# Layer 2 of a graph network: segment sums as a chain over tiles of 128 edges, and two sets of gathers moved to earlier stages

## What was changed

`GroupSums` in layer 2 gives way to a new class `TileSums`: one product `S` and one carry product `Q` for each tile, eight products a group for fourteen, and four copies of 128 x 64 (`keep`) for one. The order of the work on TensorE, ScalarE and VectorE is rewritten around it; the copy of the messages moves from VectorE to ScalarE; the identity is added to the self weight once, and one addition a group goes. The weight rows are gathered during layer 1, and three of four groups' aggregates during batch norm, which leaves 48 gathers to layer 2.

```diff
--- before.py
+++ after.py
@@ -296,6 +296,74 @@
...
+class TileSums:
+    def __init__(self, makers, dst_rows, dst_col, prev_last, width):
+        sb, psum, sem, ring = makers
...
+        self.kept = sb("run_kept", [P, 2, J, width])
+        self.sums = psum("run_sums", 2)
...
+    def select(self, eng, g, slot, turn, which=(0, 1)):
+        eng.wait_ge(self.loaded[slot], 16 * turn + 16)
+        tile = self.dst_tile[:, slot, :].rearrange("p (j c) -> p j c", j=J)
+        for i in which:
+            to, col = ((self.S, self.dst_col), (self.Q, self.prev_last))[i]
+            eng.tensor_tensor(to[:, slot], tile, cols(col, g * J, J).unsqueeze(2).to_broadcast([P, J, P]),
+                              ALU.is_equal).then_inc(self.selected, 1)
+    def add(self, eng, g, slot, j, message):
+        t = g * J + j
+        if j == 0:
+            eng.wait_ge(self.selected, 2 * g + 2)
+        if t >= 2:
+            eng.wait_ge(self.copied, t)
+        eng.matmul(self.sums[:, j % 2, 0:self.width], self.S[:, slot, j, :], message, start=True, stop=False)
+    def carry(self, eng, g, slot, j):
+        eng.wait_ge(self.copied, g * J + j + 1)
+        last = self.kept[:, slot, j - 1, :] if j else self.kept[:, 1 - slot, J - 1, :]
+        eng.matmul(self.sums[:, j % 2, 0:self.width], self.Q[:, slot, j, :], last, start=False, stop=True)\
+            .then_inc(self.summed, 1)
+    def keep(self, eng, g, slot, j):
+        eng.wait_ge(self.summed, g * J + j + 1)
+        if j == 0:
+            eng.wait_ge(self.read, g + 1)
+        eng.tensor_copy(self.kept[:, slot, j, :], self.sums[:, j % 2, 0:self.width]).then_inc(self.copied, 1)
+    def means(self, eng, g, slot, to, weight_col):
+        eng.wait_ge(self.copied, g * J + J + 1)
+        eng.tensor_tensor(to, self.kept[:, slot], cols(weight_col, g * J, J).unsqueeze(2).to_broadcast([P, J, self.width]),
+                          ALU.mult).then_inc(self.read, 1)
...
@@ -1259,6 +1327,9 @@
         statD = keep("statD", [P, (D_GROUPS + 1) * 6])
+        W_TILES = R_TILES // 2
+        rel_W = keep("rel_W", [P, W_TILES, OUT])
+        weight_rows = rel_weights.rearrange("r i o -> (r i) o")
...
@@ -1350,9 +1421,18 @@
                                                bass.IndirectOffsetOnAxis(ap=idx[:, slot, j:j + 1], axis=0))\
                             .then_inc(gathered[slot], 16)
+                def weights(n):
+                    eng.indirect_dma_start(rel_W[:, n, :], None, weight_rows,
+                                           bass.IndirectOffsetOnAxis(ap=weight_row[:, n:n + 1], axis=0))\
+                        .then_inc(w_got, 16)
                 gather(0, 0, 0)
                 gather(1, 1, 0)
-                loop_from(eng, 2, E_GROUPS, 2, gather)
+                for h in range(2, E_GROUPS):
+                    gather(h, h % 2, h // 2)
+                    for n in range((h - 2) * W_TILES // (E_GROUPS - 2), (h - 1) * W_TILES // (E_GROUPS - 2)):
+                        weights(n)
+                eng.wait_ge(w_got, 16 * W_TILES)
             @block.tensor
             def _(eng):
@@ -1490,10 +1570,8 @@
-        PRE = range(0, E_GROUPS, 2)
+        PRE = [g for g in range(E_GROUPS) if g % RING < 3]
         early = ExitStack()
-        rel_W = keep("rel_W", [P, R_TILES // 2, OUT])
-        weight_rows = rel_weights.rearrange("r i o -> (r i) o")
         A_pre = early.enter_context(nc.sbuf_tensor("A_pre", [P, len(PRE) * J, HID], F32))
         with ExitStack() as ctx:
             sb, psum, sem, ring = makers = tools(nc, ctx, "bn1")
...
@@ -1550,17 +1628,12 @@
             @block.gpsimd
             def _(eng):
-                for n in range(R_TILES // 2):
-                    eng.indirect_dma_start(rel_W[:, n, :], None, weight_rows,
-                                           bass.IndirectOffsetOnAxis(ap=weight_row[:, n:n + 1], axis=0))\
-                        .then_inc(w_got, 16)
                 for k, g in enumerate(PRE):
                     for j in range(J):
                         t = g * J + j
                         eng.indirect_dma_start(A_pre[:, k * J + j, :], None, agg1,
                                                bass.IndirectOffsetOnAxis(ap=slot_idx[:, t:t + 1], axis=0))\
                             .then_inc(a_got, 16)
-                eng.wait_ge(w_got, 16 * (R_TILES // 2))
                 eng.wait_ge(a_got, 16 * len(PRE) * J)
...
-            runs = GroupSums(makers, dst_rows, dst_col, prev_last, OUT)
+            runs = TileSums(makers, dst_rows, dst_col, prev_last, OUT)
...
-                    h, slot = 2 * k + 1, k % RING
+                    h, slot = RING * k + RING - 1, k % RING
...
-                    if h % 2 and h // 2 + RING < ODD:
-                        gather(h // 2 + RING)
+                    if h % RING == RING - 1 and h // RING + RING < REST:
+                        gather(h // RING + RING)
                     if has(h + 2):
                         put_slots(h + 2)
...
                 def turn_rows(g):
-                    k = g // 2
-                    if g % 2:
+                    k, own = g // RING, g % RING == RING - 1
+                    if own:
                         eng.wait_ge(gathered[k % RING], 16 * J * (k // RING) + 16 * J)
                     eng.wait_ge(c_A, g + 1)
                     for j in range(J):
-                        rows = A[:, k % RING, j, :] if g % 2 else A_pre[:, k * J + j, :]
+                        rows = A[:, k % RING, j, :] if own else A_pre[:, (g - k) * J + j, :]
                         ins = eng.transpose(pA[:, j * P:(j + 1) * P], rows, ident[:])
                     ins.then_inc(s_A, 1)
@@ -2084,7 +2157,10 @@
                 def own(g):
                     eng.wait_ge(c_T, g + 2)
-                    eng.wait_ge(c_Y, g + 1)
+                    if g == 0:
+                        eng.wait_ge(s_own, 1)
+                    else:
+                        eng.wait_ge(s_y, g)
...
                 third(0)
-                for g in range(E_GROUPS + 3):
-                    if has(g + 1):
-                        turn_rows(g + 1)
+                turn_rows(1)
+                for g in range(E_GROUPS + 2):
+                    two = g % 2
                     if has(g):
                         eng.wait_ge(c_O, g + 2)
-                        runs.add(eng, g, g % 2, lambda i: msg[:, g % 2, i, :])
+                        runs.add(eng, g, two, 0, msg[:, two, 0, :])
+                        runs.add(eng, g, two, 1, msg[:, two, 1, :])
+                        runs.carry(eng, g, two, 0)
+                    if has(g + 1):
+                        second(g + 1)
+                    if has(g):
+                        runs.carry(eng, g, two, 1)
+                        runs.add(eng, g, two, 2, msg[:, two, 2, :])
                     if has(g - 2):
                         turn_x1(g - 2)
                     if has(g + 1):
-                        second(g + 1)
+                        third_t(g + 1)
                     if has(g):
-                        runs.carry(eng, g, g % 2)
-                    if has(g + 1):
-                        third_t(g + 1)
+                        runs.carry(eng, g, two, 2)
+                        runs.add(eng, g, two, 3, msg[:, two, 3, :])
                     if has(g - 2):
                         own(g - 2)
+                    if has(g):
+                        runs.carry(eng, g, two, 3)
                     if has(g + 1):
                         third(g + 1)
+                    if has(g + 2):
+                        turn_rows(g + 2)
             @block.scalar
             def _(eng):
                 eng.sem_inc(c_A, 1)
                 eng.sem_inc(c_relu, 1)
                 eng.sem_inc(c_T, 1)
+                eng.sem_inc(c_O, 1)
+                def copy_message(g):
+                    eng.wait_ge(s_O, g + 1)
+                    eng.activation(msg[:, g % 2], pO[:].rearrange("p (j f) -> p j f", j=J)[:, :, 0:OUT], ACT.Copy)\
+                        .then_inc(c_O, 1)
                 def load_t(h):
                     slot = h % RING
...
                 copy(0)
                 relu_t(0)
                 relu(0)
-                for g in range(E_GROUPS + 3):
+                relu_t(1)
+                copy_message(0)
+                copy(1)
+                for g in range(E_GROUPS + 2):
                     if has(g + 1):
-                        copy(g + 1)
-                        relu_t(g + 1)
+                        relu(g + 1)
+                    if has(g + 2):
+                        relu_t(g + 2)
+                    if has(g - 2):
+                        copy_x1(g - 2)
                     if has(g - 1):
                         root(g - 1)
-                    if has(g - 2):
-                        copy_x1(g - 2)
+                        normalize(g - 1)
                     if has(g + 1):
-                        relu(g + 1)
-                    if has(g - 1):
-                        normalize(g - 1)
```

(101 more changed lines are left out.)

## The computation

```python
def sage_conv(x, src, dst, Wl, Wr, b):            # 100,000 nodes, 25,000 edges sorted by dst
    agg = jax.ops.segment_sum(x[src], dst, num_segments=n)
    deg = jax.ops.segment_sum(jnp.ones((src.shape[0],), x.dtype), dst, num_segments=n)
    agg = agg / jnp.clip(deg, 1.0)[:, None]
    return agg @ Wl.T + x @ Wr.T + b

# first network: 64 -> 128 -> 128 -> 64
h = relu(batchnorm(sage_conv(x, src, dst, Wl0, Wr0, b0), g0, be0));  res = h
h = relu(batchnorm(sage_conv(h, src, dst, Wl1, Wr1, b1), g1, be1)) + res
x = layernorm(x + sage_conv(h, src, dst, Wl2, Wr2, b2))

# second network: 32 edge types, each with a 64 x 64 weight
out = sum over edges e of (x[src[e]] @ rel_weight[edge_type[e]]) into row dst[e]
out = out / max(in_degree, 1) + x @ self_weight + bias
x = layernorm(x + out)
```

## Where the time went without the edit

| | before |
|---|---|
| median of 3 runs | 2900.63 us (2894.53 to 2905.24) |
| profiled execution, its own time | 2900.67 us |
| its span | 2899.0 us |
| granted TensorE clock, mean | 0.958 |
| busy share of the span | TensorE 91%, weight load 72%, VectorE 64%, ScalarE 51%, GpSimd 59% |
| layer 2's transposes of the first and of the last group start at | 1469.2 us and 1860.4 us |

### Its profile

How to read it: one execution, slowest core, us unless ns; L and a number is a source line. 1 busy time by engine, 2 the same in 40 slices (tenths; PEclk the granted TensorE clock), 3 DMA queues, 4 the chain that set the end, 5 groups by cost and what they waited for, 6 DMA issues and landing times. The chain is left out here.

```text
span 2899.0 us, 58588 instructions
## 1 busy us (share of the span) xinstructions
PE 2632.8 (91%) x15525; PEld 2074.4 (72%) x15525; DVE 1868.1 (64%) x6542; ACT 1472.4 (51%) x5646; POOL 1712.8 (59%) x1824
## 2 busy tenths in 40 slices
PE   2898999879999999899969999899999999999991
PEld 0786878766777777444458888777777788888891
DVE  2556556654555555233368888778888878888870
ACT  0111112115555555444424444479999997777730
POOL 0777757744333332677657777554444427777776
PEclk9999999989999999999989999999999999999955
DMA  4675758654545544578757777544444454443330
GB/s 152 182 220 150 220 151 217 185 168 143 148 151 148 152 149 140 171 211 234 226 184 231 231 229 232 156 114 116 116 114 116 113 97 113 120 120 109 100 96 21
DMA packets 488097, 452.58 MB, mean 156 GB/s; under 512 B 167578, under 2 KB 381561, under 8 KB 486931
## 3 DMA queue, kind: packets, MB, share of 16 engines
q1 hardware_dynamic: 316593, 287.04, 33.1%
q10 hardware_dynamic: 116448, 101.58, 11.4%
q0 software_dynamic: 54848, 61.56, 10.0%
HBM read 287.20 MB, written 163.96 MB: 156 GB/s over the span
## 5 line engine op out<-in xcount | busy, mean ns | idle before, releaser
L2368 POOL DMA_INDIRECT tail_A<-agg,tail_ue x228 | 220.0, 965 | 250.6 <-DMA tail_ue<-u_by_rel 178.9
L1349 POOL DMA_INDIRECT layer_Z<-agg,layer_idx x196 | 187.6, 957 | 302.1 <-DMA layer_Z<-x_src 253.4
L875 ACT ACTIVATE sums_xT<-sums_pRel,b_pair 128x256 f32<-128x256 f32 x196 | 92.8, 474 | 476.8 <-PE sums_pRel L939 464.9
L1469 DVE BATCH_NORM_STATS2 statD<-layer_pH 128x512 f32 (+1 forms) x196 | 136.7, 697 | 238.7 <-PE layer_pH L1371 238.7
L1781 PEld LDWEIGHTS tail_pU<-U_h,tail_dh 128*128 128x128 f32 x1568 | 236.3, 191 | 20.5
L858 POOL DMA_INDIRECT sums_Z<-in_x,sums_dst_i x196 | 201.1, 1026 | 81.4 <-issue 61.5
L2380 POOL DMA_INDIRECT tail_M<-msg_by_rel,rel_pos x196 | 187.5, 956 | 96.9 <-issue 55.9
L2025 POOL DMA_INDIRECT u_by_rel<-layer_ue,rel_pos x196 | 197.4, 1007 | 69.7 <-issue 62.1
L1781 PE MATMUL tail_pU<-U_h,tail_dh 128*128 128x128 f32 x1568 | 238.1, 274 | 0.0
L846 POOL DMA_INDIRECT sums_xs<-in_x,sums_src_i x196 | 199.2, 1016 | 60.1 <-issue 60.1
L2392 POOL DMA_INDIRECT out<-tail_M,out_idx x196 | 197.6, 1008 | 62.4 <-issue 61.2
(11 more groups left out here) (377 smaller groups left out, 7251.6 us busy)
## 6 DMA issues: line engine op xcount, KB each, us to landing
layer_run_dst_tile<-dst_flat SPq DMA_DIRECT2D x98, 256.0 KB
h_dst<-bn_h SPq DMA_DIRECT2D x98, 256.0 KB
sums_xd<-in_x SPq DMA_DIRECT2D x195, 128.0 KB
xT_dense<-sums_xT ACTq DMA_DIRECT2D x195, 128.0 KB
layer_xT<-xT_dense SPq DMA_DIRECT2D x195, 128.0 KB
out<-tail_o SPq DMA_DIRECT2D x195, 128.0 KB
tail_xT<-xT_dense ACTq DMA_DIRECT2D x187, 128.0 KB
sums_run_dst_tile<-dst_flat SPq DMA_DIRECT2D x49, 256.0 KB
```

Source lines behind the costliest of these rows:

```text
L1349: eng.indirect_dma_start(Z[:, slot, j, IN:P], None, agg0, bass.IndirectOffsetOnAxis(ap=idx[:, slot, j:j + 1], axis=0))\
L2368: eng.indirect_dma_start(A[:, slot, j, :], None, agg2, bass.IndirectOffsetOnAxis(ap=ue[:, slot, j, OUT:].bitcast(I32), axis=0))\
```

## Expected

The prediction took a loop through VectorE, ScalarE and TensorE to bound layer 2 at 7.9 to 8.4 us a group; against 8.04 us, 49 groups give -7 to +18 us. It forecast 2903 us, range 2866 to 2924 us.

## Measured

New time over old: 1.018, so slower.

| | before | after |
|---|---|---|
| median | 2900.26 us (2894.53 to 2905.24) | 2953.15 us (2942.42 to 2966.72) |
| ratio to before | | 1.018, 95% interval 1.0138 to 1.0222 |
| profiled execution, its span | 2899.0 us | 2952.3 us |
| granted TensorE clock, mean | 0.958 | 0.949 |
| first aggregate transposes of layer 2 | 1469.2 us | 1463.8 us |

Nearly all of the loss lies in layer 2. Between the first and the last of its 49 relus lie 49.7 us more, and from the last relu to the tail 4.5 us more. The tail takes 1013.0 us for 1009.8. Before, nearly every group took 8.03 or 8.04 us. After, the distances run from 8.28 to 12.65 us once the stage has filled.

The account below looks back on a forecast made before the run.

Parts of the forecast that it names:

- the loop through three engines: Layer 2: VectorE's keeps and factors, ScalarE's normalizing and message copy, TensorE's first carry; 7.9 to 8.4 us a group.
- TensorE and GpSimd bound layer 2 before, and twelve passes of 28 go: Layer 2: TensorE the limit at 346.5 of 350 us busy, GpSimd right behind; the change removes twelve passes from TensorE.
- The saving: TensorE in layer 2: twelve passes fewer at 0.12 us each, 1.4 us a group.
- The new order closes a loop: Layer 2: 4.3 us of keeps, 0.6, 1.42, 0.4 and 0.9 make 7.6; carry waits raise it to 7.9 to 8.4.
- The loop is the longest thing in a group: Layer 2: the loop, not TensorE's 6.6 us, sets the pace; against 8.04 us, 49 groups give -7 to +18 us.
- The sum: Loop length in layer 2, added from durations and waits between engines: 7.6 us, with carry waits 7.9 to 8.4 us.
- Moving the gathers gives about nothing: Weight gathers fit under layer 1 and batch norm is bound by TensorE, so both moves give about nothing.
- Start and drain of layer 2 stay: Both ends of layer 2, its start and its drain, were expected to stay unchanged.
- The strongest way to the other side: Layer 2: VectorE's part shorter than estimated, loop shrinks to 7.2 us, kernel ends at 2860 us; faster by over 0.5%: 0.28.
- the rivals: Other outcomes for the kernel: faster by over 0.5% 0.28, slower by over 0.5% 0.26; within 0.5% had 0.46.

## Afterwards

### Why the prediction was wrong

The main cause of the 53 us is that ScalarE's relu of the target rows (`relu_t`) now runs one group further ahead, while the three loads that feed it are issued where they were. From the issue of the last load to its use there were 11.0 us in most groups before; after, the use could have come 3.5 us behind the issue (1674.62 to 1678.15) and had to wait. ScalarE waited 49.1 us for them in 43 groups, TensorE 23.6 us behind it, and its clock fell to 1.2 GHz in stretches. With the loads issued one group earlier and nothing else changed, the kernel took 2912.18 us for 2953.15. The other 11 us are the loop through three engines that the prediction named; with the message copies moved ahead of normalizing as well, the kernel took 2870.67 us.

- **TensorE and GpSimd bound layer 2 before, and twelve passes of 28 go.** Right. The passes of the sums fell from 1372 to 784, and GpSimd was idle for 193 us ahead of its scatters where it had been 70. The saving was sized somewhat high: at the full clock, with the loads issued early, TensorE was busy for 327.4 us over 48 distances of groups, before for 379.5 us, which is 1.1 us a group less and not 1.4.
- **The new order closes a loop: fourth keep, factors, normalizing, message copy, first carry, first keep; 7.9 to 8.4 us.** Right, in mechanism and size. With early loads every group from the fourth on took 8.29 us, 0.26 us more than before, and the kernel was 11 us over the one before (forecast -7 to +18 us). First keep to fourth took 5.07 us, for an estimated 4.3 plus 0.3 to 0.8 of waits. With the loop opened as well, by copying the messages ahead of normalizing, a group took 7.38 us.
- **The loop is the longest thing in a group, and 49 groups times its length is the result.** Wrong, and this is the step that failed: in the changed kernel 48 distances of groups took 434.3 us, against 394.2 us with the loads issued early. The sum held only waits between engines and none on loads. `relu_t(g + 1)` became `relu_t(g + 2)` in the diff, in the body that still ends with `load_t(g + 3)`: that alone takes one group from the load's time. The page of the Trainium skill "SBUF — State Buffer", section "The DMA setup-cost knee (why "@ 1 MiB" ≠ asymptote)", puts a transfer at about 2 us plus its bytes over 436 GB/s; for the 640 KB of the three loads, taken as one transfer, that is an estimate of 3.5 us. The trace of after shows more: a last load issued at 1674.62 us let its relu begin at 1678.59, 4.0 us later (4.8 us from the issue of the first of the three), and 5.6 us (1691.20 to 1696.75) when gathers ran beside it.
- **The clock wasn't in the sum.** It stood at 1.00 in the window of before, and nothing in the forecast let it fall. Between 1500 and 1850 us its mean was 0.94, and 0.50 in the stretch behind a late load. Over the same 48 distances, 40.1 us lie between late and early loads. 24.6 us of it are TensorE's busy time, 352.0 us for 327.4 us with the same number of instructions, and the clock is the one difference between these that the profile shows. The other 15.5 us are idle time: 23 us more before the products of the self weight, 8 us less before the sum products, which wait for the message copy. Once layer 2 had filled, the clock fell only where loads came late: its mean over the 48 distances was 0.95 after, 0.92 with the gathers put back and 0.82 with the copies moved ahead, while it was 1.00 with early loads. So the slow clock follows from the late loads, and no run has the one without the other. The Trainium skill's page "TensorE: Matmul & The Clock Gate", section "HAM oscillation — how this bites in real kernels", tells of a matmul kernel in which TensorE waits for a DMA between bursts and starts the next burst at the slow clock. This trace agrees: the clock fell to 0.50 behind 1.34 us of idle time that a late load had caused.
- **Moving the gathers gives about nothing.** Right for the stages that took them (batch norm began and ended as before, within 6 us). Wrong for layer 2: with the gathers put back and the loads still late the kernel took 2977.26 us, 24 us more.
- **Start and drain of layer 2 stay.** Nearly: from the last relu of the hidden layer (`layer_h`) to the tail there are 28.4 us for 23.9.
- **The strongest way to the other side** was a faster kernel by a shorter loop of 7.2 us. The loop was not shorter. A late operand, the way that came true, was not among the rivals.

### What to carry to other kernels

When an order is changed, list for each operand that comes by DMA the body that issues its load and the body that uses it, before and after: a use that moves one body ahead takes about a whole period from the load's time (here 11.0 us became 3.5 us, with 8.0 us a group), and no busy share shows it. The length of a loop through several engines can be summed from durations well (8.29 us for 7.9 to 8.4), but the sum holds only if nothing outside the loop comes late. And a new order should be judged with its operands in time: the better order of the copies saved 41.5 us with early loads and cost 83 us with late ones.

### What the runs showed that was not expected

- TensorE's clock fell behind a short wait. In the stretch shown, TensorE was busy for 0.66 us between 1696 and 1698 us, with 1.34 us idle before one product, and some 7 us at 1.2 GHz followed. Elsewhere in layer 2 such waits reached 3.1 us. A steady pattern of short waits in every group did not do that: with early loads TensorE had 290.7 of 350 us busy and a clock of 1.00 throughout.
- An order that is faster by itself can make the clock fall more: with the copies ahead of normalizing and late loads it was 0.82 on average from 1500 to 1850 us, and the median group took 11.1 us, against 7.38 us with the loads in time.
- The spread between executions differs: 2942.42 to 2966.72 us with late loads, 2911.86 to 2913.82 us with early ones. Late loads alone don't explain it: with the copies moved ahead as well it was 3032.58 to 3038.64 us, hardly wider than with early loads and that order, 2865.89 to 2872.51 us.
